# Interleaving up and down products in two mixtures of experts of a four-layer kernel

## The chip, the cores and the metric

The kernel runs on one core of one Trainium2 chip, as one launch. The metric is the device time of that launch in microseconds (us), as a median of several runs. Engines are named as in the profile: PE is TensorE with its matmuls, PEld its weight loads, DVE is VectorE, ACT is ScalarE, POOL is GpSimd, SP is SyncE, which here only issues DMAs.

## The reference, cut to what matters

Four layers update x, which has 4 batches of 512 tokens of 128 numbers. Each layer adds a gated cross attention and then a gated feed-forward part. The feed-forward parts of layers 2 and 3 are mixtures of 8 experts, in which every expert is computed for every token (float32 throughout):

```
# layer 2: x is the layer-normed input, E = 8 experts, H = 128, F = 512
g = jnp.einsum('bsh,ehf->ebsf', x, w_gate)
u = jnp.einsum('bsh,ehf->ebsf', x, w_up)
h = jax.nn.silu(g) * u
expert_out = jnp.einsum('ebsf,efh->ebsh', h, w_down)
cw = router_probs * gate_weights
cw = cw / (jnp.sum(cw, axis=-1, keepdims=True) + 1e-09)
out = jnp.einsum('ebsh,bse->bsh', expert_out, cw)

# layer 3: D_MODEL = 128, FFN = 512, top 2 of 8 experts weigh in, the others with 0
for e in range(N_EXPERTS):
    h = jax.nn.gelu(xf @ w1[e] + b1[e], approximate=False)
    y = h @ w2[e] + b2[e]
    out = out + gates[:, e:e + 1] * y
```

## The kernel before, in words

The kernel is written engine by engine: each engine has its own program, and the programs meet at semaphores. There is no scheduler; the order on an engine is the order in which the Python code emits instructions. The layers follow each other (kv, norm, attend, ffn0 and so on); the two mixtures are the parts moe2 and moe3, of which moe3 is the last of the program. Both are emitted by the same functions with which = 0 or 1.

A mixture works in **units**: one expert for one batch of S = 512 tokens. The loop over r runs E // 2 = 4 **rounds**; a round takes two experts, so it has IB = 8 units (i = 0 to 7, two experts times four batches). The loop is one of the machine: its body is emitted once and run four times. With FF = 512 hidden numbers and 128 partitions a unit has NF = 4 parts.

On PE (moe_tensor, lines 2187 to 2219), `up(r, i)` emits the four parts of a unit's first product. In moe2 each part is a **pair** of matmuls 128x512, gate (L2196) and up (L2198), into two banks of PSUM; in moe3 it is one matmul (L2203) into one bank. Part k of a round (k = 4i + f) waits in moe2 for the gated product of part k - 2, because it writes over the same two banks, and in moe3 for the activation of part k - 4. `down(r, i)` emits the second product: for each of T = 4 token tiles, four matmuls 128x128 (L2215) that add up over the four parts. Its stationary operand is h_m, the activated hidden numbers, which is written in moe2 by DVE (the multiply L2310, function gate) after ACT's silu (L2244), and in moe3 by ACT's gelu (L2248) directly. Before its first matmul a down waits twice: for the accumulator's bank (semaphore acc), and until all four parts of the unit's h_m are there (semaphore h or act).

The order of the units is set by the last lines of moe_tensor: the down of unit i - 1 stands behind the up of unit i, and the loop has one more step, i = 8, with a down alone:

```
with pe.Fori(0, E // 2) as r:
    for i in range(IB + 1):
        if i < IB:
            up(r, i)
        if i >= 1:
            down(r, i - 1)
```

DVE adds each unit's down product, times the token's weight, into an accumulator (add_up: L2323, and in moe3 a bias before it, L2319) once the semaphore y says that the unit's last down matmul is done. SP loads the next round's expert weights into the same two buffers when y says that an expert's four units are done (L2170). h_m and the down banks are double-buffered by unit, ACT's silu output sg by part.

In the profile a float32 matmul shows as two records of PE with a weight load of PEld each, so that a pair of moe2 is four records, a part of moe3 two, and the 16 matmuls of a down are 32.

Of the kernel before, what the change touches and what calls it, by code (L numbers as in the profile page):

```python
# [14 lines left out]
P = 128  # L15
B = 4
S = 512
T = S // P
# [3 lines left out]
FF = 512  # L22
NF = FF // P
# [92 lines left out]
def flamingo_kernel(nc, ins, out):  # L116
    ctx = ExitStack()

    def sb(name, shape, dt=F32):
        return ctx.enter_context(nc.sbuf_tensor(name, shape, dt))  # L120
# [4 lines left out]
    with ctx:  # L125
# [20 lines left out]
        xnT = sb("xnT", [P, NT * P])  # L146
# [13 lines left out]
        def bank(i, n=1):  # L160
            return psum[:, 512 * i:512 * (i + n)]
# [15 lines left out]
        def mat(name, i=0, n=P, parts=P):  # L177
            return mats[0:parts, MAT_AT[name][0] + i:MAT_AT[name][0] + i + n]
# [1958 lines left out]
        wts = mw["w"].rearrange("p (n k) -> p n k", n=2)  # L2137
        h_m = mw["h"].rearrange("p (n f q) -> p n f q", n=2, f=NF)
# [4 lines left out]
        IB = 2 * B  # L2143
# [29 lines left out]
        def moe_tensor(pe, which, done):  # L2173
            s = ex[which]
            pe.wait_ge(turn_done, done)
            pe.wait_ge(mats_loaded[5], 16)
            pe.sem_inc(s.y.sem, s.y.ahead)
            n = 16 if which == 0 else 8
            name = "L2_ffn_w_router" if which == 0 else "L3_ffn_gate_w"
            for i in range(NT):  # L2180
                if i % T == 0:
                    pe.wait_ge(xnT_ready, xnT_count(5 + 2 * which) - B + i // T + 1)
                ins_ = pe.matmul(bank(7)[:, i * n:i * n + n], xnT[:, i * P:i * P + P], mat(name, 0, n),
                                 start=True, stop=True)
            ins_.then_inc(s.logits, 1)

            def up(r, i):
                e, b = divmod(i, B)
                if b == 0:
                    pe.wait_ge(s.loaded[e], r * 16 + 16)  # L2190
                for f in range(NF):
                    k = i * NF + f
                    if which == 0:
                        if k >= 2:
                            pe.wait_ge(s.h.sem, s.h.at(r, k - 1))
                        pe.matmul(bank(2 * (k % 2)), wts[:, e, f * P:f * P + P], xnT[:, b * S:b * S + S],  # L2196
                                  start=True, stop=True)
                        ins_ = pe.matmul(bank(2 * (k % 2) + 1), wts[:, e, FF + f * P:FF + f * P + P],  # L2198
                                         xnT[:, b * S:b * S + S], start=True, stop=True)
                    else:  # L2200
                        if k >= 4:
                            pe.wait_ge(s.act.sem, s.act.at(r, k - 3))
                        ins_ = pe.matmul(bank(k % 4), wts[:, e, f * P:f * P + P], xnT[:, b * S:b * S + S],  # L2203
                                         start=True, stop=True)
                    ins_.then_inc(s.pre.sem, 1)

            def down(r, i):
                e = i // B
                pe.wait_ge(s.acc.sem, s.acc.at(r, i - 1))
                ready = s.h if which == 0 else s.act  # L2210
                pe.wait_ge(ready.sem, ready.at(r, (i + 1) * NF))
                off = 2 * FF if which == 0 else FF
                for t in range(T):
                    for f in range(NF):
                        ins_ = pe.matmul(bank(4 + i % 2)[:, t * P:t * P + P], h_m[:, i % 2, f, t * P:t * P + P],  # L2215
                                         wts[:, e, off + f * P:off + f * P + P], start=(f == 0), stop=(f == NF - 1))
                ins_.then_inc(s.y.sem, 1)

            with pe.Fori(0, E // 2) as r:
                for i in range(IB + 1):  # L2220
                    if i < IB:
                        up(r, i)
                    if i >= 1:
                        down(r, i - 1)

        def moe_scalar(act, which, done):
            s = ex[which]
# [121 lines left out]
        def moe2_tensor(pe, use, done):  # L2349
            moe_tensor(pe, 0, done)  # L2350

        def moe3_tensor(pe, use, done):
            moe_tensor(pe, 1, done)
# [210 lines left out]
```

## Time and profile before

| what | us |
|---|---|
| median of 3 runs | 2009.05 |
| the runs | 2003.1, 2009.08, 2009.05 |
| time of the profiled execution | 2003.72 |
| its span from first to last instruction | 2001.9 |
| PE busy | 1717.9 (86%) |
| DVE busy | 1072.0 (54%) |
| ACT busy | 925.9 (46%) |

The profiled execution is one launch, recorded instruction by instruction; 1.8 us of its time lie outside the span. moe2 runs from about 1324 to 1664 us of the span and moe3 from about 1765 to the end. A busy PE means that a matmul was in flight; matmuls overlap their predecessors' ends, so the distance between the starts of two records says more of the pace than the length of one. In the granted clock of TensorE, 1.00 is the upper of its two levels (2.4 GHz) and 0.50 the lower (1.2 GHz).

### The profile page before, as it was taken

The page shows a single profiled execution, that of the slowest core. Times are in us where ns is not written, and L with a number is a line of the kernel's source. Part 1 is how long each engine was busy: PE and PEld are TensorE (multiplying, and loading weights), DVE is VectorE, ACT ScalarE, POOL GpSimd, SP SyncE. Part 2 cuts the span into 40 slices and gives each one's busy share as a digit, 9 for nine tenths or more (in the row PEclk, how much of TensorE's full clock was granted, in tenths as well). Part 3 has the DMA queues.
Part 4 walks back from the last instruction along what each step waited for, and adds up shares of the span by engine and source line. Part 5 has one row for each costly group of instructions (what it writes and reads, how often), then busy time and mean ns, then how long its engine had stood idle before and what let it go on. Part 6 is the DMA issues. An engine that isn't in the chain of part 4 may idle for free.

```text
span 2001.9 us, 34092 instructions
## 1 busy us (share of the span) xinstructions
PE 1717.9 (86%) x12914; PEld 1194.2 (60%) x12914; DVE 1072.0 (54%) x2737; ACT 925.9 (46%) x2114; POOL 465.9 (23%) x606
## 2 busy tenths in 40 slices
PE   6865275999999999997888966779999995889998
PEld 4643163777776776775456754546666663267776
DVE  6946855664664664664776748853333333232223
ACT  5854311663663663663765546622222222534442
POOL 3233011341441441443123338600000003000000
PEclk8987566999999999998999988879999997889999
DMA  6400000000000000000000013100000000000000
GB/s 238 148 1 0 0 1 0 2 1 1 1 2 1 2 2 1 1 2 1 1 1 1 1 54 107 57 32 17 16 31 16 16 0 0 22 1 21 21 21 21
DMA packets 11363, 43.21 MB, mean 22 GB/s; under 512 B 3424, under 2 KB 3552, under 8 KB 10720
## 3 DMA queue, kind: packets, MB, share of 16 engines
q1 hardware_dynamic: 11232, 41.44, 6.0%
q8 instruction: 85, 1.39, 0.3%
q14 instruction: 46, 0.38, 0.1%
HBM read 40.39 MB, written 1.05 MB: 21 GB/s over the span
## 4 chain that ended last, share of the span: by engine, by line
PE 73%; DVE 13%; ACT 5%; POOL 5%; issue 4%; DMA 0%; DVEq 0%; POOLq 0%; SPq 0%; ACTq 0%
PE psum L2215 11%; PE psum L1352 7%; PE psum L1306 7%; PE psum L1313 6%; PE psum L2196 5%; PE psum L2198 5%; PE psum L2203 5%; PE psum L1280 3%; DVE xn L238 2%; DVE junk L1138 2%; PE psum L1320 1%; POOL rstd L282 1%; PE psum L1361 1%; ACT work L624 1%; PE psum L1286 1%
## 5 line engine op out<-in xcount | busy, mean ns | idle before, releaser
L1257 POOL TENSOR_SCALAR work<-work 128x589 f32<-128x589 f32 x256 | 191.8, 763 | 390.4 <-DVE work L1462 390.4
L2215 PEld LDWEIGHTS psum<-work 128*128 128x128 f32 x2048 | 237.5, 192 | 26.8 <-issue 26.8
L1457 DVE TENSOR_SCALAR_CACHE_REDUCE work<-psum 128x589 f32<-128x589 f32 x256 | 191.0, 766 | 111.6 <-PE psum L1306 111.6
L2215 PE MATMUL psum<-work 128*128 128x128 f32 x2048 | 237.7, 275 | 0.0
L1406 ACT ACTIVATE work<-work 128x589 f32<-128x589 f32 x256 | 200.3, 790 | 50.6 <-DVE work L1457 50.1
L2244 ACT ACTIVATE work<-psum 128x512 f32<-128x512 f32 x128 | 76.5, 597 | 247.0 <-PE psum L2198 247.0
L1306 PE MATMUL psum<-work 64*128 64x384 f32 (+1 forms) x1024 | 161.9, 434 | 3.4 <-DVE work L1457 3.4
L2310 DVE TENSOR_TENSOR work<-work,psum 128x512 f32<-128x512 f32 x128 | 88.1, 688 | 133.4 <-ACT work L2244 133.0
L1352 PE MATMUL psum<-work 128*64 128x128 f32 (+1 forms) x2560 | 154.2, 275 | 0.7 <-DVE work L1468 0.4
L1352 PEld LDWEIGHTS psum<-work 128*64 128x64 f32 (+1 forms) x2560 | 138.8, 136 | 17.5 <-issue 16.1
L1414 ACT COPY work<-psum 128x512 f32<-128x512 f32 x192 | 100.1, 594 | 96.4 <-PE psum L1313 96.4
L1313 PE MATMUL psum<-ident,work 128*128 128x128 f32 x1024 | 139.2, 279 | 0.0
L2248 ACT ACTIVATE work<-psum,work 128x512 f32<-128x512 f32 x128 | 86.0, 689 | 103.4 <-PE psum L2203 101.1
L2196 PE MATMUL psum<-xnT,work 128*128 128x512 f32 x256 | 132.3, 599 | 0.7 <-DVE work L2310 0.7
L2198 PE MATMUL psum<-xnT,work 128*128 128x512 f32 x256 | 131.4, 595 | 0.0
L1306 PEld LDWEIGHTS psum<-work 64*128 64x128 f32 x1024 | 88.1, 186 | 68.1 <-issue 22.1
L1313 PEld LDWEIGHTS psum<-ident,work 128*128 128x128 f32 x1024 | 109.9, 141 | 20.1 <-issue 16.5
L2203 PE MATMUL psum<-xnT,work 128*128 128x512 f32 x256 | 116.3, 599 | 2.9 <-ACT work L2248 2.9
L325 PE MATMUL psum<-ident,xn 128*128 128x128 f32 x128 | 31.0, 390 | 91.8 <-DVEq L252 72.1
L2319 DVE TENSOR_TENSOR work<-psum,rows 128x512 f32<-128x512 f32 x32 | 22.1, 692 | 160.6 <-PE psum L2215 160.6
L2198 PEld LDWEIGHTS psum<-xnT,work 128*128 128x128 f32 x256 | 48.9, 191 | 61.8 <-issue 61.8
L859 POOL MEMSET work<- 128x2048 f32 x1 | 1.8, 1805 | 350.3 <-DVEq L2341 350.3
(362 smaller groups left out, 3010.6 us busy)
## 6 DMA issues: line engine op xcount, KB each, us to landing
work<-in_bias_dram SPq DMA_DIRECT2D x32, 616.0 KB, 3.7
work<-in_experts_dram SPq DMA_DIRECT2D x8, 768.0 KB, 4.4
work<-in_experts_dram SPq DMA_DIRECT2D x8, 514.0 KB, 3.6
mats<-in_mats_dram SPq DMA_DIRECT2D x1, 2560.0 KB, 10.7
mats<-in_mats_dram SPq DMA_DIRECT2D x1, 2048.0 KB, 11.2
rows<-in_rows_dram SPq DMA_DIRECT2D x1, 1160.0 KB, 7.8
x<-in_x_dram SPq DMA_DIRECT2D x1, 1024.0 KB, 5.7
out_dram<-x SPq DMA_DIRECT2D x4, 256.0 KB, 2.7
```

Source lines behind the costliest of these rows:

```text
L1257: pool.tensor_scalar(probs, probs, rec_a[:, d % T, j:j + 1], 1.0, ALU.mult, ALU.mult)\
L1306: ins_ = pe.matmul(psum[:, base + first:base + past], qT_a[at, p, t * P:t * P + P], kT_a[at, p, first:past], start=True, stop=True)
L1313: ins_ = pe.transpose(bank(to)[:, c * P:c * P + P], pr_a[:, d % T, j, c * P:c * P + P], ident[:, :])
L1352: ins_ = pe.matmul(bank(7)[DH * j:DH * j + DH, t * P:t * P + P], v_a[0:n, c, (2 * p + j) * DH:(2 * p + j) * DH + DH], probs, start=(c == 0 ...
L1406: act.activation(pr_a[:, d % T, j, :], pr_a[:, d % T, j, :], ACT.Exp, scale=-1.0, bias=nm_a[:, d % T, j:j + 1], accum_out=sums_a[:, d % T, ...
L1414: act.copy(pT_a[:, i, j, :], bank(bank_at)).then_inc(a_act_pT.sem, 1)
L1457: dve.tensor_scalar(pr_a[:, d % T, j, :], psum[:, scores_at(j)], -1.0, None, ALU.mult, ALU.min, accum_out=nm_a[:, d % T, j:j + 1]).then_in ...
L2196: pe.matmul(bank(2 * (k % 2)), wts[:, e, f * P:f * P + P], xnT[:, b * S:b * S + S], start=True, stop=True)
L2198: ins_ = pe.matmul(bank(2 * (k % 2) + 1), wts[:, e, FF + f * P:FF + f * P + P], xnT[:, b * S:b * S + S], start=True, stop=True)
L2203: ins_ = pe.matmul(bank(k % 4), wts[:, e, f * P:f * P + P], xnT[:, b * S:b * S + S], start=True, stop=True)
L2215: ins_ = pe.matmul(bank(4 + i % 2)[:, t * P:t * P + P], h_m[:, i % 2, f, t * P:t * P + P], wts[:, e, off + f * P:off + f * P + P], start=( ...
L2310: dve.tensor_tensor(h_m[:, i % 2, f, :], sg[:, k % 2, :], bank(2 * (k % 2) + 1), ALU.mult)\
```

## The change

`up` now emits one part f of a unit, and `down` one token tile t, and the loop alternates them: part 0 of unit i, tile 0 of unit i - 1, part 1 of unit i, tile 1 of unit i - 1 and so on. The waits stay with the part or the tile that is emitted first: the down's two waits stand ahead of tile 0, and y is raised after tile 3. The functions serve both mixtures. The number of matmuls and their operands are the same.

```diff
-            def up(r, i):
+            def up(r, i, f):
                 e, b = divmod(i, B)
-                if b == 0:
+                if b == 0 and f == 0:
                     pe.wait_ge(s.loaded[e], r * 16 + 16)
+                k = i * NF + f
...
+            def down(r, i, t):
+                e = i // B
+                if t == 0:
+                    pe.wait_ge(s.acc.sem, s.acc.at(r, i - 1))
+                    ready = s.h if which == 0 else s.act
+                    pe.wait_ge(ready.sem, ready.at(r, (i + 1) * NF))
+                off = 2 * FF if which == 0 else FF
                 for f in range(NF):
...
+                    ins_ = pe.matmul(bank(4 + i % 2)[:, t * P:t * P + P], h_m[:, i % 2, f, t * P:t * P + P],
+                                     wts[:, e, off + f * P:off + f * P + P], start=(f == 0), stop=(f == NF - 1))
+                if t == T - 1:
+                    ins_.then_inc(s.y.sem, 1)
 
             with pe.Fori(0, E // 2) as r:
                 for i in range(IB + 1):
-                    if i < IB:
-                        up(r, i)
-                    if i >= 1:
-                        down(r, i - 1)
+                    for part in range(NF):
+                        if i < IB:
+                            up(r, i, part)
+                        if i >= 1:
+                            down(r, i - 1, part)
```

The order of PE at the end of a round of moe2, before the change: the last part of unit 7, the down of unit 6, and the down of unit 7, which waits for the gated product (e2_h) of the part that stands first here.

```order
L2196 MATMUL psum<-xnT,work 128x512 [waits e2_h]
L2198 MATMUL psum<-xnT,work 128x512
L2209 REGISTER_ALU
L2215 MATMUL psum<-work 128x128 [waits e2_h,e2_acc]
L2215 MATMUL psum<-work 128x128 x15
L2209 REGISTER_ALU
L2211 REGISTER_ALU [waits e2_acc]
L2215 MATMUL psum<-work 128x128 [waits e2_h]
L2215 MATMUL psum<-work 128x128 x15
L2219 REGISTER_ALU
L2219 COMPARE_AND_BRANCH
```

The same place with the change (lines have moved up by one):

```order
L2195 MATMUL psum<-xnT,work 128x512 [waits e2_h]
L2197 MATMUL psum<-xnT,work 128x512
L2214 MATMUL psum<-work 128x128 x4
L2209 REGISTER_ALU
L2211 REGISTER_ALU [waits e2_acc]
L2214 MATMUL psum<-work 128x128 [waits e2_h]
L2214 MATMUL psum<-work 128x128 x15
L2219 REGISTER_ALU
L2219 COMPARE_AND_BRANCH
```

Between the last pair of the round and the down that needs it, sixteen matmuls of unit 6 have become four. The end of a round of moe3 has the same shape with e3_act in the place of e2_h.

The order of PE at the start of a round of moe3, before the change: the four parts of unit 0, the four of unit 1, and the down of unit 0, which waits for all four activations of unit 0 (e3_act).

```order
L2203 MATMUL psum<-xnT,work 128x512 [waits e3_loaded0]
L2203 MATMUL psum<-xnT,work 128x512 x3
L2202 ISA
L2203 MATMUL psum<-xnT,work 128x512 [waits e3_act]
L2202 REGISTER_ALU
L2203 MATMUL psum<-xnT,work 128x512 [waits e3_act]
L2202 REGISTER_ALU
L2203 MATMUL psum<-xnT,work 128x512 [waits e3_act]
L2202 REGISTER_ALU
L2203 MATMUL psum<-xnT,work 128x512 [waits e3_act]
L2209 ISA
L2215 MATMUL psum<-work 128x128 [waits e3_act,e3_acc]
```

The same place with the change:

```order
L2202 MATMUL psum<-xnT,work 128x512 [waits e3_loaded0]
L2202 MATMUL psum<-xnT,work 128x512 x3
L2201 ISA
L2202 MATMUL psum<-xnT,work 128x512 [waits e3_act]
L2209 ISA
L2211 REGISTER_ALU [waits e3_acc]
L2214 MATMUL psum<-work 128x128 [waits e3_act]
L2214 MATMUL psum<-work 128x128 x3
L2201 REGISTER_ALU
L2202 MATMUL psum<-xnT,work 128x512 [waits e3_act]
L2214 MATMUL psum<-work 128x128 x4
```

The down of unit 0 now stands behind one part of unit 1 where it stood behind four.

## Rows read from the trace of the kernel before

**Rows 1.** The page: the span, and the chain that ended last, by engine.

```profile
span 2001.9 us, 34092 instructions
...
PE 73%; DVE 13%; ACT 5%; POOL 5%; issue 4%; DMA 0%; DVEq 0%; POOLq 0%; SPq 0%; ACTq 0%
```

**Rows 2.** Stretches of both mixtures: length, busy us of five engines, granted clock, DMA.

```profile
1324.40:1327.80 3.40, 3.40 (x6) 1.56 (x7) 2.45 (x6) 1.77 (x3) 0.00 (x0) 0.54 0.01 2
...
1340.80:1661.60 320.80, 320.80 (x1505) 202.72 (x1503) 118.31 (x245) 76.12 (x124) 0.00 (x0) 1.00 0.05 15
...
1767.90:1772.90 5.00, 2.17 (x5) 0.62 (x4) 3.58 (x24) 2.31 (x4) 0.00 (x0) 1.00 0.01 2
1772.90:1993.90 221.00, 220.97 (x1272) 161.53 (x1272) 56.76 (x155) 89.09 (x130) 0.00 (x0) 1.00 0.05 14
```

**Rows 3.** Timeline, a unit inside moe2: start us, us, engine, line, idle before.

```profile
1441.02 0.69 DVE L2310 TENSOR_TENSOR work<-work,psum 128x512 f32<-128x512 f32 x1 [1.11 <-ACT work L2244]
...
1441.76 0.34 PEld L2196 LDWEIGHTS psum<-xnT,work 128*128 128x128 f32 x2 [0.52 <-DVE work L2310]
1441.90 1.02 PE L2196 MATMUL psum<-xnT,work 128*128 128x512 f32 x2
...
1445.34 3.73 PE L2215 MATMUL psum<-work 128*128 128x128 f32 x32
...
1448.91 1.02 PE L2196 MATMUL psum<-xnT,work 128*128 128x512 f32 x2
...
1459.35 1.02 PE L2196 MATMUL psum<-xnT,work 128*128 128x512 f32 x2
```

**Rows 4.** Timeline, end of round 0 and first part of round 1 of moe2.

```profile
1403.46 7.31 PE L2215 MATMUL psum<-work 128*128 128x128 f32 x64
...
1403.66 0.60 ACT L2244 ACTIVATE work<-psum 128x512 f32<-128x512 f32 x1 [1.12 <-PE psum L2198]
...
1404.30 0.69 DVE L2310 TENSOR_TENSOR work<-work,psum 128x512 f32<-128x512 f32 x1 [1.03 <-ACT work L2244]
...
1412.53 0.60 ACT L2244 ACTIVATE work<-psum 128x512 f32<-128x512 f32 x1 [6.96 <-PE psum L2198]
...
1413.26 0.69 DVE L2310 TENSOR_TENSOR work<-work,psum 128x512 f32<-128x512 f32 x1 [1.22 <-ACT work L2244]
```

**Rows 5.** Timeline, end of the last round of moe3.

```profile
1986.66 7.31 PE L2215 MATMUL psum<-work 128*128 128x128 f32 x64
...
1986.86 0.69 ACT L2248 ACTIVATE work<-psum,work 128x512 f32<-128x512 f32 x1 [0.17 <-PE psum L2203]
```

**Rows 6.** Timelines, PE and ACT at the start of rounds 0 and 1 of moe3.

```profile
1768.62 1.45 PE L2203 MATMUL psum<-xnT,work 128*128 128x512 f32 x3
1772.93 1.12 PE L2203 MATMUL psum<-xnT,work 128*128 128x512 f32 x2 [2.86 <-ACT work L2248]
...
1773.91 0.70 ACT L2248 ACTIVATE work<-psum,work 128x512 f32<-128x512 f32 x1
...
1826.78 1.28 ACT L2248 ACT_TABLE_LOAD   x1 [7.39 <-PE psum L2203]
...
1829.08 1.45 PE L2203 MATMUL psum<-xnT,work 128*128 128x512 f32 x3
...
1829.80 0.70 ACT L2248 ACTIVATE work<-psum,work 128x512 f32<-128x512 f32 x1
```

**Rows 7.** Chain in order of time, round 1 of moe2: start us, us, line.

```profile
1414.21 0.92 PE psum L2196 x2
1421.14 0.91 PE psum L2196 x2
```

**Rows 8.** Timeline, PE at the first two parts of moe2.

```profile
1324.44 2.06 PE L2196 MATMUL psum<-xnT,work 128*128 128x512 f32 x2
...
1327.77 1.02 PE L2196 MATMUL psum<-xnT,work 128*128 128x512 f32 x2
```

More of the change, by code:

```diff
@@ L2185, in moe_tensor @@
             ins_.then_inc(s.logits, 1)
-            def up(r, i):
+            def up(r, i, f):
                 e, b = divmod(i, B)
-                if b == 0:
+                if b == 0 and f == 0:
                     pe.wait_ge(s.loaded[e], r * 16 + 16)
-                for f in range(NF):
[L2192 to L2217, printed above, removed]
+                k = i * NF + f
@@ new lines, in up @@
+                if which == 0:
+                    if k >= 2:
+                        pe.wait_ge(s.h.sem, s.h.at(r, k - 1))
+                    pe.matmul(bank(2 * (k % 2)), wts[:, e, f * P:f * P + P], xnT[:, b * S:b * S + S],
+                              start=True, stop=True)
+                    ins_ = pe.matmul(bank(2 * (k % 2) + 1), wts[:, e, FF + f * P:FF + f * P + P],
+                                     xnT[:, b * S:b * S + S], start=True, stop=True)
+                else:
+                    if k >= 4:
+                        pe.wait_ge(s.act.sem, s.act.at(r, k - 3))
+                    ins_ = pe.matmul(bank(k % 4), wts[:, e, f * P:f * P + P], xnT[:, b * S:b * S + S],
+                                     start=True, stop=True)
@@ new lines, in up @@
+                ins_.then_inc(s.pre.sem, 1)
+            def down(r, i, t):
[5 more added lines that the diff above has]
+                off = 2 * FF if which == 0 else FF
+                for f in range(NF):
+                    ins_ = pe.matmul(bank(4 + i % 2)[:, t * P:t * P + P], h_m[:, i % 2, f, t * P:t * P + P],
+                                     wts[:, e, off + f * P:off + f * P + P], start=(f == 0), stop=(f == NF - 1))
+                if t == T - 1:
+                    ins_.then_inc(s.y.sem, 1)
```

## The prediction

> **What bounds the kernel now.** I read the page's chain first, for the engine on which the end hangs: it lies on PE for 73% of the span [rows 1]. Then the two stretches that the change touches. In moe2 from 1340.8 to 1661.6 us PE is busy for 320.80 of 320.80 us at a granted clock of 1.00, with DVE at 118 and ACT at 76 us; in moe3 from 1772.9 to 1993.9 us for 220.97 of 221.00 us [rows 2]. A busy PE need not be one at its pace, so I read the timeline of one unit for the distance of starts. In the downs 32 records take 3.73 us [rows 3] and 64 take 7.31 [rows 4], so the pace is (7.31 - 3.73) / 32 = 0.112 us a record. An up record takes 0.43 us, since two take 1.02 [rows 3] and three 1.45 [rows 6]. A unit of moe2 has 16 up and 32 down records: 16 x 0.429 + 32 x 0.112 = 10.4 us. Its period, from 1448.91 to 1459.35, is 10.44 [rows 3]. So inside a round no time is left between PE's records: the reader is to see that an order which only fills gaps has next to none to fill.
>
> One wait stands close to the limit. The multiply of a pair ends at 1441.71, PE's weight load for the pair after next starts 0.05 us later, at 1441.76, and its matmul at 1441.90 without a gap [rows 3]. The load needs 0.11 us (in a down each record has its own load, so that is their pace too), so it came with some 0.03 us to spare.
>
> **The change, part by part.** It adds and removes no matmul. What can change the time is where PE waits.
>
> *Ends of rounds in moe2: +3.1 us.* Before, the down of unit 6 (32 records, 3.57 us) covers the way from the last pair over ACT and DVE to the h_m that the down of unit 7 needs. Now four matmuls cover it, 8 records or 0.89 us. In the times of round 0, the downs start at 1403.46, so the down of unit 7 would be due at 1404.36. The last multiply ends at 1404.30 + 0.69 = 1404.99 [rows 4]. With 0.05 us to the load and 0.11 us of load, which nothing covers since h_m is the stationary operand, the matmul starts at 1405.15: a stall of 0.79 us, and 3.1 us over four rounds. If the load were hidden it would be 0.68 each, 2.7 in all. If DVE were late, as at the first part of a round, where it starts at 1413.26, 0.13 us after ACT's end at 1413.13 and not 0.03 to 0.04 as at 1404.30, it would be 0.88, or 3.5 [rows 4]. Behind the waiting down stand its own 16 matmuls, the loop's branch and the next round's parts; all of PE moves by the stall, and DVE's add_up with it.
>
> *Ends of rounds in moe3: +0.6 us.* The same place with one step less. The down of unit 7 is due at 1986.66 + 0.89 = 1987.55; ACT ends at 1986.86 + 0.69 = 1987.55, and with 0.05 and 0.11 PE starts at 1987.71 [rows 5]: 0.15 us, four times. Bounds: 0.05 and 0.25 each, so 0.2 and 1.0.
>
> *Starts of rounds in moe3: +3.0 us.* Here ACT starts late: in round 0 PE already pauses for it, up to 1772.93, and in the later rounds it loads its table for 1.28 us once the round's first part is there [rows 6]. Before, PE fills four banks and then four parts of unit 1, and the down of unit 0 comes late enough. Now that down stands behind one part of unit 1. In round 1 this part starts at 1829.08, so the down is due two records later, at 1829.94. The fourth activation of unit 0 ends at 1829.80 + 0.70 = 1830.50; with 0.05 and 0.11 the down starts at 1830.66: 0.72 us. In round 0 the part starts at 1772.93 with its own load exposed (1.12 us for two records, not 1.02), so the down is due 0.96 us later, at 1773.89; the fourth activation ends at 1774.61, the down starts at 1774.77: 0.88 us [rows 6]. Together 0.88 + 3 x 0.72 = 3.0 us; without the exposed loads 2.6, with ACT 0.1 us late in each round 3.4.
>
> *Starts of rounds in moe2: nothing.* The down of unit 0 takes the place of the second part of unit 1, which waited for the same multiply and got it with the 0.03 us of above. It costs between 0 and 4 x 0.06 us, the largest loss that such a wait shows (0.92 us where two records take 0.86 [rows 7]).
>
> *The waits that go: -0.2 us.* With downs between the parts, a part's two banks are freed by some 2 x 0.89 us earlier than needed. What this can give back is 0.05 us at the third part of unit 1 in each round [rows 7]; the like of it in unit 0 stays, as no down stands there. That is 0.2 us, and at most 0.4 if both losses went.
>
> *Inside a round: nothing.* The first tile of unit i - 1 now comes one part after the last part of its own unit. In moe2 h_m is ready 1404.99 + 0.05 - 1403.46 = 1.58 us after that part, and the down's load is due at 0.89 + 1.72 - 0.11 = 2.50; in moe3 it is 0.94 against 0.89 + 0.86 - 0.11 = 1.64. What covers the wait is one part of the next unit; if it were gone, the stall would be that of the rounds' ends. The switches between 128x512 and 128x128 rise from two to eight a unit. A unit's period exceeds its records by under 0.01 us with two switches [rows 3], so six more cost 0 to 0.03 us a unit, up to 1.7 us over 56 units; I take 0.
>
> *Queues.* SP loads an expert when its fourth unit is done; tile 3 of that unit stands where its down ended before, and the weights are needed half a round later. DVE's add_up waits for the same tile, behind its four multiplies as before, and is done before the next unit's first multiply. Nothing else moves.
>
> *Sum:* 3.1 + 0.6 + 3.0 - 0.2 = **+6.6 us**, with bounds of +5.1 (2.7 + 0.2 + 2.6 - 0.4) and +10 (3.5 + 1.0 + 3.4 + 0.2 + 1.7). On the profiled execution (span 2001.9, time 2003.72) this is 2010.3 us. That execution is near the lowest of the three runs, 2003.1; the median is 2009.05, since two runs stand 6 us higher. No row says where those 6 us lie, so I add the sum to the median: **2015.6 us**, with 2014 to 2019 by the bounds. A measurement of this kernel can tell about 0.3%, or 6 us, from no change; the sum lies barely beyond it.
>
> **The rivals.** *Not slower: the tight wait.* If in the runs at 2009 DVE's multiply comes 0.1 us later than in the profiled one, the third and fourth parts of every unit of moe2 stall, 2 x 32 of them. At 0.06 us each, as in unit 0 where DVE is late [rows 4, 7], that is 3.8 us; at 0.09 it is all 6. The new order, whose banks are free long before, would remove them: 2009.05 + 6.6 - 3.8 = 2011.9, or 2009.7. The lateness decides: over 0.03 us the old order pays in each unit, the new one only at its twelve stalls. For it: the margin is thin, and two levels exist. Against: the profiled execution shows nothing of it after the first two units, and moe2 is a sixth of the span. Chance 0.2.
>
> *Slower by far: the clock.* A pause of PE could bring the granted clock to its lower level. At the start of moe2, at 0.54 [rows 2], the first pair takes 1327.77 - 1324.44 = 3.33 us instead of 1.72 [rows 8], a loss of 1.6. Twelve new stalls with that price each make 19 us: 2009.05 + 6.6 + 19 = 2035. Against it: in moe3 PE pauses for 3.0 us before 1772.93 [rows 6], four times the new stalls, and the clock of that stretch is 1.00, as in all that follows [rows 2]. Chance 0.04. The Trainium skill speaks for it (TensorE: Matmul & The Clock Gate, section "A second HAM failure mode: psum-queue depth-cycling"): frequent short idles between groups of matmuls can make the clock swing between its two levels, and each swing costs throughput. By that rule the time would be the 2035 above; the trace, with 3.0 us of idle at a clock that stays at 1.00, does not agree, and I go by the trace.
>
> *Slower by more: a hiccup per unit.* PE's sequencer now stands at a wait at each unit's border while one part is left to run. If refilling the queue cost 0.1 us, 56 units would make 5.6 us: 2021. Against: before, it was released 0.14 us ahead of a matmul and left no gap [rows 3]; now it is 0.7 us or more. Chance 0.08.
>
> That the change does not do what it says can be left out: the new order of PE's instructions shows both moves.
>
> **How the numbers follow.** The forecast has 0.66, the tight wait 0.2, the hiccup 0.08, the clock 0.04, and 0.02 is left for a gain that I don't see. Of the forecast's bounds, 5.1 to 10 us, some two thirds lie beyond 6 us: slower 0.66 x 0.66 + 0.04 + 0.08 = 0.55. The rest of the forecast and most of the tight wait are the same: 0.40. Faster gets 0.05. The range starts at 2009, which takes in the tight wait at its best and a run at the lower level with the sum on it (2010.3), and ends at 2019, the upper bound; the hiccup, the clock and a gain lie outside, under 2 in 10.
>
> **What would show it.** In the timeline after: at each round's end in moe2 a gap of 0.7 to 0.9 us ahead of the last sixteen downs, released by DVE; in moe3 one of 0.15 us, released by ACT; at the second unit of each round of moe3 a gap of 0.7 to 0.9 us, released by ACT. Between them, units with a period of 10.4 and 7.0 us and a clock of 1.00. The three later rounds should be longer by 0.7 us each in moe2 and 0.9 in moe3. The forecast is wrong if units get shorter than their records make them, if gaps appear within rounds, or if those named are absent.

## The result and the profile after

Over 20 runs the changed kernel takes 2014.47 us in the median (2009.83 to 2016.55), the kernel before 2007.41 us (2001.87 to 2009.08, 20 runs, the three shown at first among them). The ratio is 1.0038 with a 95% interval of 1.0031 to 1.0045: slower by 7.6 us (6.2 to 9.0). The prediction was +6.6 us and 2015.6 us; the change was right in direction and, within 1 us, in size; the time came nearer than its working earned, as the part on the prediction shows.

| what | before | after |
|---|---|---|
| median of 20 runs | 2007.41 | 2014.47 |
| span of the profiled execution | 2001.9 | 2014.6 |
| moe2, from its first up to its last down | 337.2 | 340.2 |
| moe3, from its first up to its last down | 229.0 | 234.3 |

The two profiled executions differ by 12.7 us, more than the medians. 4.2 us of that lie ahead of moe2, whose first up starts at 1328.67 here and at 1324.44 before [rows 8]; the change touches nothing there, and runs of one kernel differ as much. Most of it arises between 278 and 370 us of the span, where PE came through 300 records before and 248 after, at a granted clock of 0.72 and 0.67 (window, length, busy us of PE, PEld, DVE, ACT and POOL, granted clock, DMA share, GB/s):

```profile
278.00:370.00 92.00, 65.39 (x300) 43.24 (x300) 47.83 (x171) 26.03 (x56) 17.80 (x23) 0.72 0.00 0
278.00:370.00 92.00, 64.72 (x248) 42.95 (x248) 45.91 (x165) 24.71 (x54) 17.30 (x22) 0.67 0.00 0
```

The two mixtures together take 8.2 us more (2.9 and 5.3), and this is what the rest explains. Their bounds are single lines of PE's timeline. Before the change, the last down of moe2 and the first up of moe3 (the other two are in [rows 8] and [rows 5]):

```profile
1654.81 6.86 PE L2215 MATMUL psum<-work 128*128 128x128 f32 x60
1764.96 5.11 PE L2203 MATMUL psum<-xnT,work 128*128 128x512 f32 x8
```

After it, all four:

```profile
1328.67 2.05 PE L2195 MATMUL psum<-xnT,work 128*128 128x512 f32 x2
1665.00 3.84 PE L2214 MATMUL psum<-work 128*128 128x128 f32 x32 [0.52 <-DVE work L2311]
1772.28 5.27 PE L2202 MATMUL psum<-xnT,work 128*128 128x512 f32 x8
2001.78 4.78 PE L2214 MATMUL psum<-work 128*128 128x128 f32 x40
```

The chain that ended last hardly moves; PE still holds most of the span, 72% for 73% [rows 1].

```profile
PE 72%; DVE 13%; ACT 5%; POOL 5%; issue 4%; DMA 0%; DVEq 0%; POOLq 0%; SPq 0%; ACTq 0%
```

What PE waits for in the mixtures tells more. These are the lines of the view of waits for PE's matmuls in the two mixtures, without those of other stages (what waits, what released it, us in total, times, longest). Before:

```profile
PE psum L2203 <- ACT work L2248: 2.9, 1, 2.9
PE psum L2196 <- DVE work L2310: 0.7, 1, 0.7
```

After:

```profile
PE psum L2202 <- ACT work L2249: 2.7, 1, 2.7
PE psum L2214 <- DVE work L2311: 2.1, 4, 0.5
PE psum L2214 <- ACT work L2249: 1.9, 4, 0.6
PE psum L2195 <- DVE work L2311: 0.7, 1, 0.7
```

The two single waits at the mixtures' starts were there. New are the downs (L2214): four waits for DVE's multiply, at the ends of moe2's rounds, and four for ACT's activation, at the starts of moe3's. The view counts only the time in which the engine stood idle, after the modelled end of the matmul before; in distances of starts each loss is about 0.26 us longer.

The timeline of the changed kernel at the end of round 0 of moe2 (start us, us, engine, line):

```profile
1410.33 1.05 PE L2214 MATMUL psum<-work 128*128 128x128 f32 x8
...
1410.53 0.60 ACT L2245 ACTIVATE work<-psum 128x512 f32<-128x512 f32 x1 [2.01 <-PE psum L2197]
...
1411.16 0.69 DVE L2311 TENSOR_TENSOR work<-work,psum 128x512 f32<-128x512 f32 x1 [1.92 <-ACT work L2245]
...
1411.90 3.20 PEld L2214 LDWEIGHTS psum<-work 128*128 128x128 f32 x28 [0.71 <-DVE work L2311]
1411.90 3.28 PE L2214 MATMUL psum<-work 128*128 128x128 f32 x27 [0.52 <-DVE work L2311]
```

Eight records of unit 6 start at 1410.33, so unit 7's down is due at 1410.33 + 8 x 0.112 = 1411.22. DVE ends at 1411.85, PE starts 0.05 us later, 0.68 us late. The 27 records of it in this view take 3.28 us, where 26 x 0.112 + 0.27 = 3.18 would do (0.27 us is the length of one record): the 0.10 us is the first load, which nothing covers. Together 0.78 us, the 0.79 of the forecast; [rows 4] show the same place before, where the 64 records of both downs follow each other without a gap.

Inside a round nothing is lost. PE in a unit of moe2, from one second tile to that of the next unit:

```profile
1371.18 1.05 PE L2214 MATMUL psum<-work 128*128 128x128 f32 x8
...
1381.62 1.05 PE L2214 MATMUL psum<-work 128*128 128x128 f32 x8
```

The period is 1381.62 - 1371.18 = 10.44 us, as before [rows 3], with eight switches a unit between 128x512 and 128x128 instead of two.

The end of a round of moe3 loses little. At the end of round 0 26 records take 3.22 us, where 25 x 0.112 + 0.27 = 3.07 would do, the 0.15 us of the forecast.

```profile
1831.04 3.22 PE L2214 MATMUL psum<-work 128*128 128x128 f32 x26
```

The start of moe3 holds the one thing that the forecast did not have. PE's lines in round 0, one after the other, and one of round 1:

```profile
1780.24 1.12 PE L2202 MATMUL psum<-xnT,work 128*128 128x512 f32 x2 [2.69 <-ACT work L2249]
1781.97 1.78 PE L2214 MATMUL psum<-work 128*128 128x128 f32 x8 [0.61 <-ACT work L2249]
1783.55 1.91 PE L2202 MATMUL psum<-xnT,work 128*128 128x512 f32 x2
1785.25 1.30 PE L2214 MATMUL psum<-work 128*128 128x128 f32 x8
1786.38 1.02 PE L2202 MATMUL psum<-xnT,work 128*128 128x512 f32 x2
...
1840.55 1.16 PE L2214 MATMUL psum<-work 128*128 128x128 f32 x8 [0.44 <-ACT work L2249]
```

The first down is due 0.96 us after 1780.24 and starts at 1781.97, 0.77 us late, and its load costs 0.10 more. But then the same matmuls are slow: 8 records take 1.78 us (1.16 in round 1, 1.05 undisturbed) and two up records 1.91 (1.02). From 1781.97 to 1786.38 are 4.41 us for two tiles and a part that need 0.89 + 0.86 + 0.89 = 2.64: 1.8 us lost, 0.1 of it the load. The stretches show the clock (columns as above):

```profile
1775.20:1780.20 5.00, 2.35 (x5) 0.69 (x4) 3.60 (x24) 2.29 (x4) 0.00 (x0) 0.97 0.00 2
1780.20:1782.00 1.80, 1.15 (x3) 0.32 (x3) 0.00 (x0) 1.80 (x4) 0.00 (x0) 1.00 0.00 0
1782.00:1786.00 4.00, 4.00 (x15) 2.97 (x16) 0.00 (x0) 1.00 (x2) 0.00 (x0) 0.57 0.00 0
1786.00:2006.50 220.50, 219.17 (x1257) 159.35 (x1256) 56.76 (x155) 86.54 (x126) 0.00 (x0) 1.00 0.05 14
```

After PE's long pause and the new one behind it, the granted clock is 0.57 on average from 1782 to 1786 us, mostly its lower level. Before, it stayed at 1.00 from the long pause on [rows 2].

In sum: four ends of moe2 at 0.78, four ends of moe3 at 0.15, the starts of moe3 at 0.87 and three times 0.71, less the 0.2 of the waits that go, make 6.5 us; the clock's fall makes 1.7 more. That is the 8.2 us.

### The profile page after: what moved, and what is told of

It is laid out like the page before. It is cut to its first block, busy times and chain, and to the rows that moved or that the text cites. A ratio compares the mean times of both kernels' runs of the same rounds, so it can differ in the third digit from the quotient of the medians.

```text
span 2014.6 us, 34036 instructions
## 1 busy us (share of the span) xinstructions
PE 1726.5 (86%) x12914; PEld 1201.7 (60%) x12914; DVE 1070.3 (53%) x2737; ACT 925.7 (46%) x2114; POOL 464.4 (23%) x606
## 3 DMA queue, kind: packets, MB, share of 16 engines
HBM read 40.39 MB, written 1.05 MB: 21 GB/s over the span
## 4 chain that ended last, share of the span: by engine, by line
PE 72%; DVE 13%; ACT 5%; POOL 5%; issue 4%; DMA 0%; DVEq 0%; POOLq 0%; SPq 0%; ACTq 0%
PE psum L2214 11%; PE psum L1352 7%; PE psum L1306 7%; PE psum L1313 6%; PE psum L2195 5%; PE psum L2197 5%; PE psum L2202 5%; PE psum L1280 3%; DVE xn L238 2%; DVE junk L1138 2%; PE psum L1320 1%; POOL rstd L282 1%; PE psum L1361 1%; ACT work L624 1%; PE psum L1286 1%
## 5 line engine op out<-in xcount | busy, mean ns | idle before, releaser
L2214 PEld LDWEIGHTS psum<-work 128*128 128x128 f32 x2048 | 264.8, 192 | 114.3 <-issue 103.8
L2214 PE MATMUL psum<-work 128*128 128x128 f32 x2048 | 267.7, 276 | 4.0 <-DVE work L2311 2.1
L2202 PE MATMUL psum<-xnT,work 128*128 128x512 f32 x256 | 131.2, 605 | 2.7 <-ACT work L2249 2.7
L2195 PE MATMUL psum<-xnT,work 128*128 128x512 f32 x256 | 132.3, 599 | 0.7 <-DVE work L2311 0.7
L2197 PE MATMUL psum<-xnT,work 128*128 128x512 f32 x256 | 131.3, 595 | 0.0
```

## The experiments

All times are against runs of the kernel before on the same chip; us are the ratio's excess times some 2005 us, and the interval behind a ratio is its 95% interval.

### Which edge of a round costs what

Three kernels put the old order back in one unit or two of each round, the first (old_edges) with this edit, the others with `i == IB - 1` (old_ends) and `i == 1` (old_starts):

```diff
                 for i in range(IB + 1):
+                    whole = i in (1, IB - 1)
                     for part in range(NF):
                         if i < IB:
                             up(r, i, part)
-                        if i >= 1:
+                        if i >= 1 and not whole:
                             down(r, i - 1, part)
+                    for part in range(NF if whole else 0):
+                        down(r, i - 1, part)
```

Both edges as before the change:

> Tiles and parts alternate in units 2 to 6 of each round; at the second unit and at the last unit of a round the whole up stands ahead of the whole down, as before the change. My theory (the loss is the stalls at the two edges of a round and nothing inside it): PE's gaps at the edges vanish, the time is that of the kernel before within its uncertainty, -0.2 us. Rival hiccup (each alternating unit costs a little): 40 such units remain, +4 us at 0.1 us each, seen as units longer than their records. Rival tight wait (the old order pays in each unit of the mixture of layer 2 in the slower runs): 2 to 4 us below the kernel before.

Measured: 1.0004 (0.9995 to 1.0013), no difference. The stretch over nearly all of moe2:

```profile
1346.00:1660.00 314.00, 314.00 (x1448) 197.91 (x1447) 115.05 (x242) 75.55 (x123) 0.00 (x0) 1.00 0.05 15
```

PE is busy for 314.00 of 314.00 us with 20 of moe2's units still alternating, and moe2 takes 337.2 us as before, from 1325.71 to 1655.63 + 7.31 = 1662.94:

```profile
1325.71 2.05 PE L2195 MATMUL psum<-xnT,work 128*128 128x512 f32 x2
1655.63 7.31 PE L2214 MATMUL psum<-work 128*128 128x128 f32 x64
```

So neither the switches nor the sequencer's waits cost anything. Nor did the tight wait cost anything in the runs of before: a gain of 2 to 4 us would lie below the interval's lower end, 0.9995, a gain of 1.0 us.

The ends as before, the starts as in the change:

> As the change, but at the last unit of each round the whole up stands ahead of the whole down. My theory: the four gaps of 0.78 us and the four of 0.15 us ahead of the last sixteen downs vanish, and the starts of the rounds keep theirs: +2.8 us against the kernel before (3.0 less 0.2), and 1.8 more if the clock falls again in the first round of layer 3's mixture. Rival (the clock or something else makes the whole loss): the time stays at that of the change, +7 us.

Measured: 1.0019 (1.0010 to 1.0028), +3.8 us (2.0 to 5.6). The whole loss of 7 us is excluded; the time does not tell 2.8 us from the 4.6 with the clock's fall, but the trace does. The clock falls again, right behind the new pause:

```profile
1774.00:1778.00 4.00, 3.92 (x14) 2.92 (x15) 0.00 (x0) 0.81 (x3) 0.00 (x0) 0.57 0.00 0
```

The starts as before, the ends as in the change:

> As the change, but at the second unit of each round the whole up stands ahead of the whole down. My theory: the gaps at the second unit of the rounds of layer 3's mixture (0.87 and three of 0.71 us) vanish, and the clock stays at 1.00 in its first round, since PE then has one long pause there and not two; the ends of the rounds keep their gaps: +3.7 us against the kernel before. If the clock's fall does not hang on that second pause, it is still seen here, +5.5 us.

Measured: 1.0020 (1.0011 to 1.0029), +4.0 us (2.2 to 5.8), where 3.7 was expected without a fall of the clock and 5.5 with it. The same stretch behind the long pause has no fall:

```profile
1781.00:1785.00 4.00, 3.94 (x12) 2.03 (x13) 0.00 (x0) 3.78 (x8) 0.00 (x0) 1.00 0.00 0
```

The two halves, 0.0019 and 0.0020, make 0.0039, and the change cost 0.0038. The whole loss lies at the edges of the rounds.

### The change in one mixture

For moe3 all units keep the old order (`whole = which == 1 and i >= 1`; moe2_only).

> The change in the mixture of layer 2 alone; that of layer 3 is as before. My theory: four gaps of 0.78 us at the ends of its rounds, no loss of 0.05 us at the second unit: +2.9 us against the kernel before. Rival tight wait: the mixture of layer 2 gets shorter in the slower runs, so the time is at or below that of the kernel before.

Measured: 1.0021 (1.0011 to 1.0031), +4.2 us (2.2 to 6.2), with the expected 2.9 inside. Its trace has the four waits at the ends of moe2's rounds and no other new one:

```profile
PE psum L2214 <- DVE work L2314: 2.1, 4, 0.5
```

The rival's gain is excluded.

### Is it ACT's table load that makes the starts of moe3 late?

Ahead of the first Gelu of each round ACT loads its table, 1.28 us in the trace (ACT_TABLE_LOAD). Here (one_load) one small Gelu stands ahead of the loop, in the changed kernel; in the trace of this run no load is left in the loop.

```diff
                 act.activation(mw["pr"][:, 0:NT * E], mw["lg"][:, 0:NT * E], ACT.Exp).then_inc(s.exps, 1)
+                act.activation(spare[:, :], ident[:, 0:2], ACT.Gelu)
```

> As the change, with one small Gelu of ACT between the weights' Exp and the loop of layer 3's mixture, so that ACT enters the loop with its Gelu table and loads none inside (the built program has no table load in that loop). My theory (the stall at the start of rounds 1 to 3 is ACT being late by its table load): the three gaps of 0.71 us shrink to some 0.15 us, since the fourth activation then ends 0.9 us after its part and one part covers 0.75. Round 0 keeps its pause, its 0.87 us and the clock's fall. So 1.7 us below the change, some +5 to +6 us against the kernel before. Rival (the wait for four activations costs 0.7 us whatever the table does): the gaps stay, +7 us.

In the changed kernel ACT starts round 1 with the load:

```profile
1836.79 1.28 ACT L2249 ACT_TABLE_LOAD   x1 [4.86 <-PE psum L2202]
1838.08 3.00 ACT L2249 ACTIVATE work<-psum,work 128x512 f32<-128x512 f32 x5
```

Without it, at the same place, the fourth activation and the first down:

```profile
1833.06 0.69 ACT L2250 ACTIVATE work<-psum,work 128x512 f32<-128x512 f32 x1 [0.17 <-PE psum L2202]
...
1833.80 0.97 PEld L2214 LDWEIGHTS psum<-work 128*128 128x128 f32 x8 [0.75 <-ACT work L2250]
```

Now ACT follows its part after 0.17 us and ends at 1833.75. The down was due at 1833.72 (its unit-1 part starts two records earlier, at 1832.86) and starts at 1833.80, with 0.10 us of load: 0.18 us where it was 0.71. PE's waits for ACT at a down fall from four to one, that of round 0:

```profile
PE psum L2214 <- ACT work L2250: 0.6, 1, 0.6
```

So the table load makes the later rounds' starts late. The time, 1.0034 (1.0021 to 1.0048) or +6.8 us in 5 runs, is on the expected side of the change's 7.6 but too uncertain to tell 1.7 us; the cause rests on the trace.

### What the alternating order is good for

A memset of 768 columns ahead of DVE's multiply makes every h_m of moe2 late; it changes no value. The same line goes into both kernels:

```diff
                     if f == 0:
                         dve.wait_ge(s.y.sem, s.y.at(r, i - 1))
+                    dve.memset(earlier.rearrange("p t s -> p (t s)")[:, k % 2 * 768:k % 2 * 768 + 768], 0.0)
                     dve.tensor_tensor(h_m[:, i % 2, f, :], sg[:, k % 2, :], bank(2 * (k % 2) + 1), ALU.mult)\
```

In the old order (late_before):

> The kernel before with a DVE memset of 768 columns ahead of each multiply of layer 2's mixture, so that h_m comes some 0.68 us later (1.77 us for 2048 columns in the trace of before). In the old order the third part of each unit waits for the multiply of the first: a stall of 0.64 us in each of 32 units and one more in the first two units of a round, +23 us against the kernel before. Rival (the old order has slack that the trace does not show): well under half of it.

In the new order (late_after):

> The change with the same memset. In the new order units inside a round have 0.9 us of cover and do not stall; at the edges of each round of layer 2's mixture three waits at its start and the one at its end grow by 0.64 to 0.68 us: 10.4 us on top of the change's 7, +17 us against the kernel before, so some 5 us less than the old order with the same memset. Rival (the new order is worse at everything): +30 us, more than the old order.

Measured: 1.0135 (1.0119 to 1.0150), +27 us (24 to 30), in the old order, and 1.0088 (1.0072 to 1.0103), +18 us (14 to 21), in the new one. The 17 expected for the new order lie inside, the 23 for the old one do not: in its trace a stall is 0.71 us and not 0.64, as the load behind it is not covered. PE's waits for DVE in moe2, old order and then new:

```profile
PE psum L2196 <- DVE work L2311: 17.5, 36, 1.5
```

```profile
PE psum L2214 <- DVE work L2312: 5.1, 4, 1.3
PE psum L2195 <- DVE work L2312: 4.9, 8, 1.5
```

The old order pays in 36 places, one in each of 32 units and one more in each round; the new one in 12, all at the rounds' edges, two at each start (three were expected) and one at each end. A later h_m costs the old order more than the new one, and here the changed order wins by 9 us. In the kernel as it is h_m is not late.

### PE's long pause at the start of moe3

The trace of before points to it [rows 6]: PE stands for 3.0 us because ACT waits for DVE's routing before it starts on the first unit, 10.2 us at its Exp:

```profile
ACT work L2235 <- DVE work L2297: 10.2, 1, 10.2
```

In this kernel (gelu_first), with PE's old order, ACT does the first unit's Gelus ahead of the Exp, and the loop is shifted by one unit, its last seven units written out behind it (`gelus(r, units)` emits the Gelus of these units). As in one_load, one small Gelu stands ahead of the loop. Cut to the part for moe3:

```diff
+            if which == 1:
+                gelus(0, [0])
+                act.wait_ge(s.sm, 1)
                 act.activation(mw["pr"][:, 0:NT * E], mw["lg"][:, 0:NT * E], ACT.Exp).then_inc(s.exps, 1)
+                act.activation(spare[:, :], ident[:, 0:2], ACT.Gelu)
+                with act.Fori(0, E // 2 - 1) as r:
+                    gelus(r, range(1, IB + 1))
+                gelus(E // 2 - 1, range(1, IB))
+                return
```

> The kernel before with its old order on PE; on ACT the four Gelus of layer 3's first unit now stand ahead of the Exp of the routing weights, whose input comes late from DVE, and the loop over rounds is shifted by one unit. My theory (PE's pause of 3.0 us at the start of layer 3's mixture is ACT waiting for DVE's routing before it starts the first Gelu): the pause vanishes, -3.1 us against the kernel before, faster than both kernels. Rival (the pause moves: the late Exp delays the weights, the add and so PE): a gap of up to 3 us some units later, no gain.

Measured: 0.9989 (0.9980 to 0.9998), -2.2 us (-4.0 to -0.4), with the expected -3.1 inside: faster than both kernels. The pause is gone; PE is busy in all of the stretches where it stood:

```profile
1768.50:1771.80 3.30, 3.30 (x6) 1.51 (x6) 3.15 (x42) 0.69 (x1) 0.00 (x0) 0.57 0.01 2
1771.80:1780.00 8.20, 8.20 (x42) 5.33 (x41) 3.12 (x18) 7.45 (x11) 0.00 (x0) 1.00 0.00 0
```

The same ACT program with the new order on PE (gelu_first_after) also tests why the clock fell:

> The change's order on PE with ACT's Gelus of layer 3's first unit ahead of the Exp, and no table load in that loop. My theory (the clock fell at the start of layer 3's mixture because a second pause of PE followed the long one): with the long pause gone, the down of unit 0 waits 0.15 us only and the clock stays at 1.00; the ends of the rounds keep 0.78 and 0.15 us. In all 2.9 + 0.6 + 0.6 - 3.1 = +1 us against the kernel before, 6 us below the change. Rival (any short pause at that place brings the clock down): the clock is seen at its lower level again, +3 us.

Measured: 1.0011 (1.0000 to 1.0021), +2.2 us (0.0 to 4.2) with the expected 1 inside. The down of unit 0 still waits (0.18 us), and the clock stays at 1.00:

```profile
1779.00:1783.00 4.00, 4.00 (x25) 2.99 (x25) 1.12 (x4) 3.94 (x7) 0.00 (x0) 1.00 0.00 0
```

So a wait of 0.18 us at that place does not bring the clock down. Over all traces, the fall is there in each kernel that has both pauses in round 0 of moe3 (the change, old_ends, one_load, late_after), and in none of the seven others, five of which have the long pause alone (before, old_edges, old_starts, moe2_only, late_before). That the second pause is needed is shown by old_starts, which takes it away. That the long one is needed is not shown as firmly: no run has a pause of 0.87 us there without it. Short pauses alone did not do it elsewhere: in late_before three stalls (one of 1.6 and two of 0.7 to 0.8 us) come within 13 us at the start of moe2, at a clock of 1.00.

```profile
1332.00:1345.00 13.00, 10.56 (x24) 3.94 (x23) 8.36 (x16) 3.27 (x6) 0.00 (x0) 1.00 0.00 0
```

Which length or distance of the second pause decides was not tried.

## Why the prediction was right

*The time and the sum.* The forecast of 2015.6 us lies 1.1 us above the measured 2014.47, and that is closer than the working deserves: the median it started from, 2009.05 of three runs, came out 1.6 us lower over 20 runs, and the change cost more than its sum, 0.5 us by the medians and 1.0 by the ratio. That two errors stand against each other is luck; the terms below can be read in the trace one by one.

*The bound.* PE had no gap inside the rounds, so a new order could add waits and take away next to none. Shown: with the edges put back the time is that of before.

*Ends of rounds.* Forecast 0.79 and 0.15 us, four times each, 3.7 in all; in the trace 0.78 and 0.15. Shown also by old_starts, which keeps these alone and is 4.0 us slower (2.2 to 5.8).

*Starts of rounds in moe3.* Forecast 0.88 and three times 0.72; in the trace 0.87 and 0.71. The cause, ACT late by its table load, is shown for rounds 1 to 3 by one_load. In round 0 ACT waits for the routing; with its first Gelus ahead of that (gelu_first_after) the wait there is 0.18 us.

*The waits that go.* Forecast -0.2 us. Of the two small losses of a round [rows 7] the one in unit 1 is gone in the trace; too little for a time to show.

*Switches and the sequencer: nothing.* Right: the period is 10.44 us with eight switches, and old_edges, with 40 alternating units in both mixtures, takes the time of before. The 0.1 us a unit of the hiccup is in no run.

*The tight wait.* It did not come, and its price was counted double: late_before pays once a unit, not twice, since a stall of the third part delays the fourth as well. The 6 us between runs of the kernel before, for which the working had no row, do not lie in moe2. The trace of gelu_first, with PE's old order, reaches moe2 3.5 us later than that of before, and its moe2 takes the same 337.2 us, from 1327.91 to 1657.83 + 7.31 = 1665.14:

```profile
1327.91 2.05 PE L2196 MATMUL psum<-xnT,work 128*128 128x512 f32 x2
1657.83 7.31 PE L2215 MATMUL psum<-work 128*128 128x128 f32 x64
```

*The clock.* Here the working had a hole. The forecast took it from a pause of 3.0 us at a clock of 1.00 that pauses a quarter as long are harmless, and gave the rival 0.04, with all twelve stalls at 1.6 us each. In the mixtures a pause by itself left the clock at 1.00 in all traces, long or short. But one of the twelve stalls comes 1 us behind the long pause, and there the clock fell, once, and cost 1.7 us; the working priced the stalls one by one and did not ask what lies ahead of each. The rival's mechanism exists at one place of twelve, so the sum should have been some 8 us and not 6.6; the measured 7.6 (6.2 to 9.0) holds both, so it is the trace and not the time that tells them apart. Of the swing between the two levels that the Trainium skill describes for frequent short idles (TensorE: Matmul & The Clock Gate, section "A second HAM failure mode: psum-queue depth-cycling"), the traces show one fall and one rise, at that place alone; at the other eleven stalls the clock stays at 1.00.

## What to carry to other kernels

Before interleaving two products on an engine, look whether it has gaps inside the loop at all; if the distances of starts equal the records' pace, the new order can only move waits, and what counts is the first and the last unit of a round, where the work that used to cover a latency is cut short. The old, blockwise order at the rounds' edges with alternation inside cost nothing here (1.0004, 0.9995 to 1.0013). Inside the rounds the alternation also took a later producer without a stall (late_after); both in one kernel were not run. And look for the pause that is there in both kernels: here ACT's order at the start of a mixture made the kernel faster (-2.2 us), which no order on PE did.

## What the runs showed that was not expected

The clock can hold over a pause of 3.0 us and fall after a second one of 0.9 us that follows 1 us later: in four traces of four with both, at 1.7 us of cost each.

The loop of moe3, which ACT enters behind an Exp, loads a table in every turn, four times 1.28 us in the changed kernel; one small Gelu ahead of the loop took the loads out of all four turns (one_load). In the old order this load was hidden; it became visible when the down that waits for ACT was moved forward.
